# Splitting the last mixer write of a fused attention and FFN layer by token halves, and interleaving the last layer norm

### What is the reference?

```python
qkv = query @ W_qkv.T + b_qkv             # only q and v are used
cq, cv = haar(q, 3), haar(v, 3)           # three levels over tokens
prod = [cq[j] * wq[j] * cv[j] * wv[j] for j in range(3)] + [cq[3] * cv[3]]
a = inverse_haar(prod)
x = layernorm(x + a @ W_out.T + b_out)
h = silu(x @ w_gate.T / 127) * (x @ w_up.T / 127)
y = layernorm(x + h @ w_down.T / 127)     # int8 weights
```

### Which lines change?

It does three things. The last mixer call (chunk 7) writes its output in two halves of 1024 tokens, with a tracked object of its own for the first half, and the chunk 7 matmuls of group 0 wait for that first half alone. In the second layer norm, for all groups, each chunk is subtracted into a temporary of its own and multiplied from there into the output, one chunk after the other; before, the subtraction was in place, and group 3 did eight subtractions first and then eight multiplications. The eight stores of group 3 all go out on SyncE's queue, where four of them were on GpSimd's.

```diff
@@ mixer(c), the last two operations
-        mslice = mix[:, c * TOK:(c + 1) * TOK]
-        me, mo = _halves(mslice, 8)
-        tt(me, a1..., d1q..., ALU.add, [rc], [r_mixc[c]])
-        tt(mo, a1..., d1q..., ALU.subtract, [rc], [r_mixc[c]])
+        if c == 7:
+            for hh_, res_ in ((0, r_mix7a), (1, r_mixc[7])):
+                msl = mix[:, c * TOK + 1024 * hh_: c * TOK + 1024 * (hh_ + 1)]
+                me, mo = _halves(msl, 8)
+                a1h = a1[:, 512 * hh_:512 * (hh_ + 1)].rearrange("p (b i) -> p b i", i=4)
+                d1h = d1q[:, 512 * hh_:512 * (hh_ + 1)].rearrange("p (b i) -> p b i", i=4)
+                tt(me, a1h, d1h, ALU.add, [rc], [res_])
+                tt(mo, a1h, d1h, ALU.subtract, [rc], [res_])
+        else:
+            ...
@@ wout_group(g), g == 0
-                _wout_mm(g, oc, bank, wbf, wres, [7], False, True)
+                _wout_mm(g, oc, bank, wbf, wres, [7], False, True,
+                         k7res=r_mix7a)
@@ _emit_norm, the branch of the second layer norm
-                if phase != 2:
-                    tt(out_ap, in_ap, msb, ALU.subtract,
-                       [out_res, r_msb[par]], [out_res])
-                if phase != 1:
-                    tt(out_ap, out_ap, rr, ALU.mult,
-                       [out_res, r_r[par]], [out_res])
+                ntmp = v32(o_ntmp + 2048 * (i % 2), TG)
+                tt(ntmp, in_ap, msb, ALU.subtract, [out_res, r_msb[par]], [r_ntmp[i % 2]])
+                tt(out_ap, ntmp, rr, ALU.mult, [r_ntmp[i % 2], r_r[par]], [out_res])
@@ ln2_stages(g)
-        if g == 3:
-            for lo in range(0, NCH, 2):
-                st.append(mk_norm(lo, 1))
-            for lo in range(0, NCH, 2):
-                st.append(mk_norm(lo, 2))
-                st.append(mk_store(lo, 1, DQ))
-                st.append(mk_store(lo + 1, 1, GQ))
-        else:
-            for lo in range(0, NCH, 2):
-                st.append(mk_norm(lo))
-                st.append(mk_store(lo, 2))
+        for lo in range(0, NCH, 2):
+            st.append(mk_norm(lo))
+            if g == 3:
+                st.append(mk_store(lo, 1))
+                st.append(mk_store(lo + 1, 1))
+            else:
+                st.append(mk_store(lo, 2))
```

More of the change, by code:

```diff
@@ L235, in _build_nc @@
     r_mixc = [_Res() for _ in range(NCH)]
+    r_mix7a = _Res()
     r_qt = _Res()
@@ L413, in mixer @@
         tt(a1o, a2.rearrange("p (b i) -> p b i", i=2), d2q.rearrange("p (b i) -> p b i", i=2), ALU.subtract, [rc], [rc])
-        mslice = mix[:, c * TOK:(c + 1) * TOK]
-        me, mo = _halves(mslice, 8)
-        tt(me, a1.rearrange("p (b i) -> p b i", i=4), d1q.rearrange("p (b i) -> p b i", i=4), ALU.add, [rc], [r_mixc[c]])
-        tt(mo, a1.rearrange("p (b i) -> p b i", i=4), d1q.rearrange("p (b i) -> p b i", i=4), ALU.subtract, [rc], [r_mixc[c]])
+        if c == 7:
[7 more added lines that the diff above has]
+        else:
+            mslice = mix[:, c * TOK:(c + 1) * TOK]
+            me, mo = _halves(mslice, 8)
+            tt(me, a1.rearrange("p (b i) -> p b i", i=4), d1q.rearrange("p (b i) -> p b i", i=4), ALU.add, [rc], [r_mixc[c]])
+            tt(mo, a1.rearrange("p (b i) -> p b i", i=4), d1q.rearrange("p (b i) -> p b i", i=4), ALU.subtract, [rc], [r_mixc[c]])
     def proj_chunk0(w0q, w0v):
@@ L511, in _build_nc, with _wout_mm @@
     wout_rr = [0]
-    def _wout_mm(g, oc, bank, wbf, wres, ks, start, stop):
+    def _wout_mm(g, oc, bank, wbf, wres, ks, start, stop, k7res=None):
         parts = []
         for k in ks:
+            mres = k7res if (k == 7 and k7res is not None) else r_mixc[k]
             parts.append((
@@ L520, in _wout_mm @@
                     start=(s and k == ks[0]), stop=(st and k == ks[-1])),
-                (wres, r_mixc[k]), (r_pb[bank],)))
+                (wres, mres), (r_pb[bank],)))
         P.op("tensor", "pe", 1, *parts)
@@ L607, in ln_group, with _norm @@
               (r_r[par],), (r_r[par],)))
[L608 to L612, removed]
+        def _norm(lo=0, hi=NCH, bf_norm=bf_norm, outs=outs, src_res=src_res,
+                  bfap=bfap, bfres=bfres, rr=rr, msb=msb, par=par):
+            _emit_norm(bf_norm, outs, src_res, bfap, bfres, rr, msb, par, lo, hi)
         if defer_norm:
@@ L616, in ln_group, with _emit_norm @@
         return None
-    def _emit_norm(bf_norm, outs, src_res, bfap, bfres, rr, msb, par,
-                   lo=0, hi=NCH, phase=0):
+    def _emit_norm(bf_norm, outs, src_res, bfap, bfres, rr, msb, par, lo=0, hi=NCH):
         if bf_norm:
@@ L704, in _build_nc @@
     wgu_slot = [0]
-    r_wdbf = [_Res().inherit(*r_mixc) for _ in range(4)]
+    r_wdbf = [_Res().inherit(*r_mixc, r_mix7a) for _ in range(4)]
     y2bf = v16(o_y2bf, NCH * TG)
@@ L711, in _build_nc @@
     o_dtmp = o_mix + 24576
-    r_dtmp = [_Res().inherit(*r_mixc) for _ in range(4)]
+    r_dtmp = [_Res().inherit(*r_mixc, r_mix7a) for _ in range(4)]
     dtmp_rr = [0]
@@ L727, in s_stats, with mk_norm, mk_store @@
                               pre_bf=True, defer_norm=True)
-        def mk_norm(lo, phase=0):
-            return lambda: box[0](lo, lo + 2, phase)
-        def mk_store(lo, w, Q=None):
+        def mk_norm(lo):
+            return lambda: box[0](lo, lo + 2)
+        def mk_store(lo, w):
             def s_store():
-                tok = (Q or DQ).dma(lambda e, g=g, ybase=ybase, lo=lo, w=w: e.dma_start(
+                tok = DQ.dma(lambda e, g=g, ybase=ybase, lo=lo, w=w: e.dma_start(
                          out=y_d.rearrange("(c p) t -> p c t", p=128)[
```

### Where does the old version spend its time?

The page is one execution under the profiler, slowest core; times in us unless marked ns, Lnnn a source line. Parts: engine busy times, 40 slices in busy tenths (PEclk is TensorE's granted clock), DMA queues, the critical chain, the costliest instruction groups (busy, mean ns, idle before and its releaser), DMA issues.

```text
span 755.4 us, 9921 instructions; the slowest of 8 cores (753.5 to 755.4 us)
## 1 busy us (share of the span) xinstructions
PE 702.8 (93%) x3200; PEld 314.9 (42%) x3200; DVE 311.9 (41%) x516; ACT 196.2 (26%) x295; POOL 68.4 (9%) x119
## 2 busy tenths in 40 slices
PE   1699999989989999999999999999999999999980
PEld 0144444434434444444444444444444444444430
DVE  0238888887955431211212264243312121122725
ACT  1244443244433111111112232411111111123220
POOL 2011011000010100110101001011011101000001
PEclk9799999999999999999999999999999999999996
DMA  7943443564132222222613455034222225243703
GB/s 195 305 86 57 94 74 65 128 170 127 43 98 71 66 74 84 84 60 80 223 42 129 164 179 184 29 113 131 92 84 84 66 75 195 84 167 126 237 0 112
DMA packets 34321, 84.56 MB, mean 112 GB/s; under 512 B 4832, under 2 KB 4832, under 8 KB 33248
## 3 DMA queue, kind: packets, MB, share of 16 engines
q0 software_dynamic: 22016, 61.87, 28.0%
q1 hardware_dynamic: 12256, 22.06, 9.7%
HBM read 54.56 MB, written 10.49 MB: 86 GB/s over the span
## 4 chain that ended last, share of the span: by engine, by line
PE 89%; DMA 4%; DVE 4%; issue 1%; ACT 1%; SPq 0%; DVEq 0%; POOLq 0%; ACTq 0%
PE pb L792 44%; PE pb L825 22%; PE pb L367 12%; PE pb L517 6%; DMA t_X<-x 4%; PE pb L582 2%; PE pb L588 2%; DVE t_fsc L266 1%; PE pb L427 1%; DVE t_sc L266 1%; ACT t_sc L443 1%; DMA t_sc<-wgu 1%; DVE t_sc L285 0%; SPq L315 0%; DVE t_h L806 0%
## 5 line engine op out<-in xcount | busy, mean ns | idle before, releaser
L792 PE MATMUL pb<-t_sc 128*128 128x512 bf16 x1536 | 333.9, 380 | 2.4 <-DMA t_sc<-wgu 2.4
L792 PEld LDWEIGHTS pb<-t_sc 128*128 128x128 bf16 x1536 | 150.6, 98 | 185.1 <-issue 5.1
L825 PE MATMUL pb<-t_h,t_mix 128*128 128x512 bf16 x768 | 166.4, 379 | 2.6 <-DVE t_h L806 2.6
L806 DVE TENSOR_TENSOR t_h<-pb,t_sg 128x512 bf16<-128x512 f32 x96 | 66.4, 691 | 235.5 <-PE pb L792 227.0
L801 ACT ACTIVATE t_sg<-pb 128x512 f32<-128x512 f32 x96 | 57.1, 597 | 255.1 <-PE pb L792 235.1
L825 PEld LDWEIGHTS pb<-t_h,t_mix 128*128 128x128 bf16 x768 | 75.0, 98 | 93.7 <-issue 3.5
L266 DVE TENSOR_TENSOR t_sc<-t_sc 128x512 bf16<-128x512 bf16 (+3 forms) x144 | 80.4, 575 | 51.9 <-ACT t_sc L846 28.3
L367 PE MATMUL pb<-t_sc 128*128 128x512 bf16 x448 | 97.0, 379 | 1.4 <-ACT t_sc L374 1.4
L771 POOL DMA_DIRECT2D t_sc<-wgu x48 | 33.8, 704 | 371.9 <-PE pb L792 292.2
L367 PEld LDWEIGHTS pb<-t_sc 128*128 128x128 bf16 x448 | 43.7, 98 | 54.5 <-issue 1.8
L517 PE MATMUL pb<-t_mix,t_sc 128*128 128x512 bf16 x256 | 57.6, 387 | 2.1 <-DVE t_mix L266 2.1
(11 more groups left out here) (47 smaller groups left out, 241.8 us busy)
## 6 DMA issues: line engine op xcount, KB each, us to landing
t_sc<-wgu POOLq DMA_DIRECT2D x48, 512.0 KB, 3.7
t_mix<-wd POOLq DMA_DIRECT2D x32, 768.0 KB, 4.4
t_sc<-wos SPq DMA_DIRECT2D x32, 256.0 KB, 3.4
t_X<-x SPq DMA_DIRECT2D x4, 1024.0 KB, 19.4
t_X<-x POOLq DMA_DIRECT2D x4, 1024.0 KB, 26.0
y<-t_X SPq DMA_DIRECT2D x8, 512.0 KB, 6.0
t_sc<-wq POOLq DMA_DIRECT2D x8, 256.0 KB, 5.5
t_sc<-wv POOLq DMA_DIRECT2D x8, 256.0 KB, 3.6
```

What stands on the lines that cost most here:

```text
L792: lambda e, bank=bank, wsel=wsel, k=k, g=g, wgubf_ap=wgubf_ap: e.matmul(pb[bank], wgubf_ap[:, wsel * 1024 + 128 * k: wsel * 1024 + 128 * ( ...
L806: (lambda e, hsl=hsl, sgap=sgap, ubank=ubank: e.tensor_tensor(out=hsl, in0=pb[ubank], in1=sgap, op=ALU.mult), (r_pb[ubank], r_sg[pidx]), ( ...
L825: lambda e, bank=bank, hc=hc, gi=gi, wdbf_ap=wdbf_ap: e.matmul(pb[bank], wdbf_ap[:, 128 * hc:128 * (hc + 1)], h[:, hc * 1024 + gi * TG: hc ...
```

### How long did it take before?

| what | value |
|---|---|
| the two times taken | 755.97 and 824.00 us (median 789.98) |
| profiled execution, time | 756.94 us |
| profiled execution, span of the slowest core | 755.4 us (cores: 753.5 to 755.4) |
| TensorE matmul busy | 702.8 us, 93% of the span |
| VectorE busy | 311.9 us, 41% |
| ScalarE busy | 196.2 us, 26% |
| GpSimd busy | 68.4 us, 9% |
| chain that ended last, by engine | PE 89%, DMA 4%, DVE 4% |

### Did it help?

New time over old: 0.9965, so close to no change.

| | before | after |
|---|---|---|
| median time | 756.33 us (11 runs) | 753.81 us (12 runs) |
| ratio to before | | 0.9965, 95% interval 0.9955 to 0.9976 |
| profiled execution, time | 756.94 us | 754.54 us |
| profiled execution, span of the slowest core | 755.4 us | 753.0 us |
| spans of the cores | 753.5 to 755.4 us | 747.3 to 753.0 us |

The kernel became 0.35% faster, about 2.6 us; the interval, 1.8 to 3.4 us, leaves out zero. In some runs, of the kernel before as well, the cores of a die ran at a lower clock for long stretches; the ratios leave these runs out.

What follows compares the result with a forecast made beforehand. TensorE was taken to bound the kernel, 702.8 of 755.4 us being matmuls. The terms -0.6 and +0.8 gave +0.2 us on 755.97 us, forecast as 756.3 us, range 753.8 to 759.3.

Steps and rivals of the forecast that it cites:

- 0.6 us saved between the last mixer and W_out: Before W_out, group 0 waits for only half of the `mix` write, so its matmuls start about 0.6 us earlier.
- 0.8 us lost at the end of the kernel: After the last statistics, VectorE ends 1.1 us later and the moved last store gives back about 0.3 us.
- the gap between the last mixer and W_out: TensorE's idle time before W_out, 2.10 us before the change, was expected to stay near 1.5 us.
- the low clock behind it: Granted clock 0.64 over 4.6 us after TensorE's wait for `mix`; expected to stay, so no saving was counted.
- the dip: Low TensorE clock at the start of W_out's last matmuls; its disappearance would save some 1.7 us more.
- The move of the last store from GpSimd to SyncE: At the kernel's end, issuing the last store on SyncE, behind one other, gives back about 0.3 us.
- VectorE's longer end: In group 3's second layer norm, interleaving subtractions and multiplications makes VectorE end 1.1 us later.
- wait for `rr`: In group 3's norm, the first multiplication waits for ScalarE's result; VectorE stands still 0.9 us, until 739.3 us.
- the extra waits between dependent operations: In group 3's interleaved norm, three waits a pair of chunks where there were two, 0.7 us in all.
- idle 0.5 us between the two runs of eight: VectorE idle time between group 3's eight subtractions and eight multiplications, 0.5 us, expected to go away.
- The second layer norm of groups 0 to 2: It runs while TensorE is busy, with VectorE at 41%, and was forecast to cost nothing.

### Why was the prediction right or wrong?

The forecast was no change: 0.6 us saved between the last mixer and W_out, 0.8 us lost at the end of the kernel, +0.2 us on 755.97 us, put at 756.3 us. The measured ratio is 0.9965, 2.6 us faster, and the median of 753.81 us lies at the very lower end of the range, 753.8 to 759.3. Timed alone, the split of the mixer write saved 2.2 us, where 0.6 was forecast. The interleaved norm alone cost 1.0 us and the move of the stores alone saved 1.7, so the end saved 0.7, where a loss of 0.8 was forecast. (The three add up to 2.9 us, which agrees with 2.6 within their intervals.) The sum was wrong at both places, and in the same direction.

**The main cause is TensorE's clock behind the seam, the place where the mixer ends and W_out goes on.** The prediction said that the gap between the last mixer and W_out would stay near 1.5 us and that the low clock behind it would stay too. The first half was right (1.56 us measured, 2.10 before, so 0.5 us sooner where 0.6 was forecast), the second wrong, and this is the step that failed most. Before, seven of eight cores fell from the upper level of the clock (2.4 GHz) to the lower (1.2 GHz) behind 2.1 us without a matmul; after, behind 1.56 us, none. With the split of the mixer write alone the kernel took 754.21 us, 2.2 us less than before in the same comparison, four times what the earlier start can give. And with the write left whole and three worthless matmuls put into the gap, so that nothing started sooner and only the idle time was shorter, the ratio to before was 0.9966, 2.6 us less. The prediction had even priced the dip, at 1.7 us, but gave it no weight in the sum. The price itself was right: from the first chunk 7 matmul to the end of the last one of W_out, the cores of before that fell need 51.9 us (51.7 in one), and with the worthless matmuls the cores, none of which fell, need 50.2, 1.7 us less. In the changed kernel only 0.7 us of it shows there (mean of the cores), since TensorE, once quick, waits for ScalarE to empty the banks (1.28 us in the core of the page). Another 0.8 us of the mean core came from the last group's statistics, where three cores fell to the lower clock and not seven, behind an idle time that is 2.48 us in both kernels; why fewer fell there is open.

The Trainium skill, page "TensorE: Matmul & The Clock Gate", Part 1, says that the array's clock is gated by how busy the array has lately been. The trace with the worthless matmuls agrees: with three of them in the gap, the granted clock of the 7 us behind it is 1.00 in core 0, where it was 0.76.

**The move of the last store from GpSimd to SyncE was mis-sized.** The prediction gave it 0.3 us, by the two issue times. It read when the store was issued, and not what follows a store of GpSimd's. In the kernel before, the last store lands at 753.33 us in the core of the page and SyncE is done at 753.41, but GpSimd's last DRAIN, a record of the program's closing, ends at 755.14 and the span at 755.4: in every core, the DRAIN ends 1.81 us behind the last landing. With all late stores on SyncE the span ends 0.3 us behind the landing. With the four stores moved to SyncE and nothing else changed, the kernel was 1.7 us faster than before, with them moved to ScalarE's queue 1.6 us, and with the move undone in the changed kernel about 1.2 us of the gain were lost. The row that told of it before the change was the closing barrier in the waits of SyncE's queue, 1.9 us.

**VectorE's longer end was seen, and too small.** The prediction had 1.1 us for the interleaving, measured were 1.7. Its wait for `rr`, the factor that ScalarE computes and the multiplications need, was right (0.9 forecast, 1.04 measured), and so were the extra waits between dependent operations, 0.7 us: each of the four pairs of chunks takes 2.98 us, where its four operations took two times 1.40 before. But the "idle 0.5 us between the two runs of eight" which was to be given back was never there: the first run starts at 737.67 and lasts 5.67 us, so it ends behind 743.25, where the second starts. The chain of waits of before showed that stretch as "issue" (start, duration, what); the operation was running.

```profile
742.64 0.06 DVE t_fsc L266
742.71 0.55 issue
743.25 0.70 DVE t_fsc L266
```

**Landings were not in the sum.** Spread over 9 us in place of 5, the stores leave the last two idle DMA engines: the last landing comes 3.59 us behind VectorE's end, 5.00 before (4.25 and 4.60 in two other kernels with the stores as before). It gives back 0.7 to 1.4 us of the 1.7 that the interleaving costs, and with the interleaved norm alone the kernel was 1.0 us slower.

**What was right.** The second layer norm of groups 0 to 2 costs nothing: first gate and up matmul to last down matmul, 513.78 us in both kernels in the middle core. Nothing moved the time by 2%.

In the profiled executions, the mean core lost or gained from before to after: TensorE's wait for the mixer -0.5 us, W_out from chunk 7 on -0.7, the way to the end of the last statistics -0.8, VectorE's part +1.7, the last landing -1.4, the close -1.8. That sums to 3.5 us less, and the time fell by 2.6. Part of the rest is chance in single executions, as with the landing above. Over the executions that the ratios use, the mean of the cores' spans went from 752.8 us (25 of before, from the comparison with the single steps) to 750.0 us (11 of after), 2.8 us less, and that of the slowest cores, which set the time, from 754.9 to 752.3. In the profiled execution of after, the three cores that fell to the lower clock at the end are the three slowest, but the slowest, at 753.0 us, had also reached its first W_out matmul 2.7 us later than the fastest, at 747.3 us, which the change has no part in.

### What carries over to other kernels?

A short idle time of TensorE has two prices, the time itself and the clock behind it. Here 0.5 us less of idling by an earlier start was worth 2.2 us, and 1.3 us less of it by worthless matmuls 2.6 us, so look up the granted clock behind each gap, core by core, and give its loss a chance in the sum. Before a kernel ends, let the last stores go out from an engine other than GpSimd, and read the closing barrier in the waits. Where elementwise work hides behind the wait for a scalar, keep it there: interleaving cost 1.7 us on VectorE, more than the earlier stores gave back, and alone it made the kernel 1.0 us slower.

### What was not expected of the hardware?

- GpSimd's DRAIN ended 1.81 us behind the last landing in all 40 cores of the five profiles with late GpSimd stores (before, the norm alone, the split alone, the worthless matmuls, after with four stores on GpSimd). The last landing was that of GpSimd's own last store each time. What fills the 1.81 us no record shows.
- Behind TensorE's idle time of 2.1 us the clock fell in 24 of 32 cores, behind 1.6 us and below in none of 32, one profiled execution of each kernel. In the FFN, where TensorE waits once for weights, it fell in 2 of the 4 cores that waited 2.1 to 2.5 us, and in none of the 60 that waited 1.2 to 1.9 us.
- Behind an idle time of 2.48 us before the last statistics, equal in all kernels, it fell in 27 of 32 cores of the kernels with the whole gap at the seam, and in 10 of 32 of the others. Of the 24 cores that fell at the seam, 23 fell there too; of the 40 that did not, 14. In all 23 cores that fell at both, the second fall starts 573.44 us behind the first, though the two waits of TensorE end 573.2 to 573.8 us apart. So when the clock falls is not set by the program alone, and the first fall need not cause the second; no run settles why the two go together.
- A VectorE operation on 128x512 f32 starts 0.61 us behind one that it needn't wait for and 0.79 to 0.80 us behind one that it waits for (740.28 behind 739.67, and 738.87 behind 738.08, in after).
